# Four graph layers in one kernel: the last stages by groups of four node tiles

## The chip, the cores and the metric

The kernel runs on one core of a Trainium2 chip. The metric is the device time of one execution in microseconds (us), the median of three runs; lower is better. A profile is one further execution, recorded instruction by instruction.

## The reference

The graph has 3125 nodes with 64 features and 100,000 edges (sender, receiver, 64 edge features). Four graph networks follow each other, each on `relu(layernorm(x))` and each added to x: four attention layers; a message network; three mean-aggregating layers with batch norm; one degree-normalised layer.

```python
h = relu(layernorm(x)); x = x + attention_layers(h, src, dst)
h = relu(layernorm(x))
m = relu(relu(concat(h[src], h[dst], edges) @ mW1 + mb1) @ mW2 + mb2)
y = relu(concat(h, segment_sum(m, dst)) @ nW1 + nb1) @ nW2 + nb2
x = x + h + layernorm(y) * ln_scale + ln_offset
g = relu(layernorm(x)); outs = []
for i in range(3):
    g = (segment_sum(g[src], dst) / max(deg, 1)) @ Wl[i].T + b[i] + g @ Wr[i].T
    g = relu(gamma[i] * (g - mean(g)) * rsqrt(var(g) + 1e-5) + beta[i])   # over all nodes
    outs.append(g)
x = x + concat(outs) @ Wp.T + bp
f = relu(layernorm(x)) @ W.T + b
s = rsqrt(1 + outdegree)
x = x + (f * s + segment_sum((f * s)[src], dst)) * s / (1 + indegree)
```

## The kernel before, in words

The nodes lie in 25 tiles of 128 rows (the last has 53). An early stage counts the edges between every pair of nodes into a matrix in DRAM, `c16_d`: 25 tiles of senders, each 128 x 3125 half-precision counts, 800 KB. A segment sum over all nodes is then a matrix product of features and counts, a **pass**: for each tile of senders TensorE multiplies the features, split into bf16 parts (`hp12`, `hp3`), by the counts, over seven column groups of 512 (the seventh has 53) into seven PSUM banks. There are four passes (three layers and the last network). A flag in memory says whether the half-precision counts can be used (the "dense" way, taken here) or full-precision ones.

Five engines run their own programs in order, tied by hand-written semaphores: SyncE (SP) issues loads, GpSimd (POOL) gathers edge rows in the message stage and is idle afterwards, ScalarE (ACT) copies and rectifies, TensorE (PE) multiplies, VectorE (DVE) does the rest. `barrier` (L632) closes a phase on all five.

The stages that the diff touches, by their lines in the profile:

- *Message stage* (L1783 to L1820 on TensorE, L2576 to L2622 on VectorE): edges in 220 groups. VectorE's `receivers` (L2576) makes the one-hot rows that the first product of each group (L1797) takes. Untouched but for what stands ahead of it.
- *Node network*: for each of seven groups of four node tiles TensorE transposes (L1849), ScalarE copies (L1338), TensorE multiplies (L1852), ScalarE rectifies (L1340), TensorE multiplies again (L1857) and VectorE adds a bias (L2643). Each step waits for the one before and nothing of the next group is begun meanwhile. Then VectorE does the layernorm (`normed`, L1930 to L1950) over all 25 tiles, the scale, the offset and the additions (L2647 to L2652), and the barrier follows.
- *Start of the passes*: layernorm again, over all tiles; TensorE transposes the features (L1864), ScalarE copies them (L1346); VectorE clears two buffers (L2658, L2662) and splits the features in four operations over all tiles (`sums`, L2677 to L2683).
- *A pass* (`sums` on TensorE, L1868): products with zeros open (L1873) and close (L1887) the banks; between them the 350 products (L1882), in a loop over the ring. SP loads the count tiles (L906) into a ring of five slots; a load waits until TensorE has used the slot's tile and, in the first pass, until VectorE has also summed it along its columns for the out-degree (L2673). After the pass VectorE copies all 3125 columns (L2692, last pass L2694).
- *After a pass*: TensorE applies two weight matrices per column group (L1907, L1908); ScalarE copies with the bias (L1349); VectorE takes mean, subtracts, sums squares (L2706 to L2712); root (L1351), scale and shift; ScalarE rectifies all columns (L1353); TensorE turns 25 tiles back, with the projection beside (L1912); ScalarE and VectorE take both halves (L1355, L2723); VectorE splits the features for the next pass.
- *Ahead of the last pass*: layernorm, transposition (L1864), copy (L1358), the output product (L1917), bias, degree factors (L2731 to L2741), split.
- *End*: last pass, copy, products with the identity (L1923), three operations over all tiles (L2745 to L2749), two output DMAs (L917, L918).

SP's load of a count tile (L903 to L905) waits first for TensorE, then for VectorE:

```python
wait_reg(eng, s_ringf, layer * T + (t + 1), m_gate)
eng.wait_ge(s_rings, t + 1)
eng.dma_start(cnt[:, t % RING, 0:N], c16_d[t, :, 0:N]).then_inc(s_ring[t % RING], 16)
```

## Time and profile before

| what | value |
|---|---|
| runs, median (lowest to highest) | 4579.85 us (4579.68 to 4582.56) |
| the profiled execution, its own time | 4593.13 us |
| its span, first to last instruction | 4591.3 us |
| busy share of the span | PE 75%, DVE 62%, POOL 49%, ACT 17% |

The busy shares are means over stages with different limits, so they say little about the last 650 us, where GpSimd does nothing and the others take turns. The chain of waits follows the execution back from its last instruction: at each step to the instruction whose end released it.

### The profile page before, as it was taken

The page shows a single profiled execution, that of the slowest core. Times are in us where ns is not written, and L with a number is a line of the kernel's source. Part 1 is how long each engine was busy: PE and PEld are TensorE (multiplying, and loading weights), DVE is VectorE, ACT ScalarE, POOL GpSimd, SP SyncE. Part 2 cuts the span into 40 slices and gives each one's busy share as a digit, 9 for nine tenths or more (in the row PEclk, how much of TensorE's full clock was granted, in tenths as well). Part 3 has the DMA queues.
Part 4 walks back from the last instruction along what each step waited for, and adds up shares of the span by engine and source line. Part 5 has one row for each costly group of instructions (what it writes and reads, how often), then busy time and mean ns, then how long its engine had stood idle before and what let it go on. Part 6 is the DMA issues. An engine that isn't in the chain of part 4 may idle for free. (4 is left out here: it accounts for less than half of the span.)

```text
span 4591.3 us, 54434 instructions
## 1 busy us (share of the span) xinstructions
PE 3426.3 (75%) x14436; PEld 1757.4 (38%) x14437; DVE 2849.8 (62%) x7613; ACT 798.5 (17%) x1473; POOL 2265.1 (49%) x2223
## 2 busy tenths in 40 slices
PE   4655689888999789888888756667666676487767
PEld 2222234343334333343333344445444444333333
DVE  8787778877888688887878833333433343481121
ACT  2333100000000100001000023333333333100000
POOL 3000367756777477774777556666666666000000
PEclk6555799988999799998999867777787777587768
DMA  4555523223332233222332123333333333254324
GB/s 112 137 140 137 125 73 77 70 49 87 79 74 73 60 75 77 73 63 72 74 73 71 49 59 71 70 69 71 72 71 71 70 72 71 62 175 153 110 85 147
DMA packets 487431, 392.94 MB, mean 86 GB/s; under 512 B 304148, under 2 KB 401108, under 8 KB 486964
## 3 DMA queue, kind: packets, MB, share of 16 engines
q1 hardware_dynamic: 314804, 252.60, 20.4%
q0 software_dynamic: 69376, 76.41, 8.6%
q10 hardware_dynamic: 102912, 60.10, 5.0%
q8 instruction: 128, 2.10, 0.2%
q14 instruction: 211, 1.73, 0.1%
HBM read 314.22 MB, written 67.53 MB: 83 GB/s over the span
## 5 line engine op out<-in xcount | busy, mean ns | idle before, releaser
L998 POOL DMA_INDIRECT arena<-tab_d,sS x1284 | 1428.8, 1113 | 667.4 <-issue 365.6
L1633 PE MATMUL ps<-arena 128*65 128x512 f32 (+1 forms) x3200 | 1409.0, 586 | 133.4 <-DVE arena L2396 87.7
L2396 DVE SCALAR_TENSOR_TENSOR arena<-arena 128x512 f32<-128x512 f32 (+1 forms) x1600 | 1040.6, 712 | 231.5 <-remote 186.0
L1033 POOL DMA_INDIRECT arena<-h_d,sS x831 | 792.9, 954 | 500.0 <-issue 232.8
L1633 PEld LDWEIGHTS ps<-arena 128*65 128x65 f32 x3200 | 424.2, 142 | 869.2 <-issue 621.1
L1394 PE MATMUL ps<-arena 128*128 128x250 f16 x939 | 241.1, 397 | 182.4 <-PEq L627 182.0
L1783 PE MATMUL ps<-ident,arena 128*128 128x128 f32 x831 | 166.3, 332 | 236.6 <-DMA arena<-in_edge_attr_dram 150.6
L1800 PE MATMUL ps<-arena,W1ca 128*128 128x512 f32 (+1 forms) x440 | 312.7, 803 | 12.2 <-ACT arena L1278 6.3
L1595 PEld LDWEIGHTS ps<-arena 128*65 128x65 f32 x2568 | 199.6, 139 | 270.8 <-issue 141.0
L2123 DVE TENSOR_SCALAR arena<-arena 128x128 f16<-128x128 f16 x939 | 233.9, 249 | 78.6 <-DVEq L627 78.6
L1882 PE MATMUL ps<-arena 128*128 128x512 f16 (+1 forms) x1400 | 271.9, 354 | 2.5 <-DMA arena<-c_d 2.5
L1820 PE MATMUL ps<-W2s,arena 128*128 128x64 f32 x1662 | 272.1, 318 | 0.0
L2622 DVE TENSOR_TENSOR arena<-ps,b2b 128x256 f32<-128x256 f32 (+1 forms) x220 | 89.8, 408 | 285.2 <-DVEq L627 258.1
L1820 PEld LDWEIGHTS ps<-W2s,arena 128*128 128x128 f32 x1662 | 265.1, 241 | 2.3 <-issue 1.2
L2126 DVE TENSOR_SCALAR arena<-arena 128x250 f16<-128x250 f16 x939 | 265.3, 283 | 0.0
L2591 DVE SCALAR_TENSOR_TENSOR arena<-arena 128x256 f32<-128x256 f32 (+1 forms) x220 | 90.7, 412 | 264.9 <-issue 172.0
L1595 PE MATMUL ps<-arena 128*65 128x60 f32 (+7 forms) x2568 | 215.7, 226 | 52.5 <-DVE arena L2340 34.4
L1278 ACT ACTIVATE arena<-ps 128x512 f32<-128x512 f32 (+1 forms) x220 | 126.1, 573 | 601.2 <-ACTq L627 498.7
L1394 PEld LDWEIGHTS ps<-arena 128*128 128x128 f16 x939 | 92.6, 122 | 329.0 <-issue 310.2
L1783 PEld LDWEIGHTS ps<-ident,arena 128*128 128x128 f32 x831 | 116.5, 177 | 254.3 <-issue 253.8
L2597 DVE TENSOR_TENSOR arena<-arena 128x256 bf16<-128x256 f32 (+1 forms) x220 | 90.5, 412 | 181.4 <-issue 114.3
L1810 PE MATMUL ps<-arena 128*128 128x193 bf16 x831 | 140.2, 303 | 84.2 <-PEq L627 50.6
(321 smaller groups left out, 3475.0 us busy)
## 6 DMA issues: line engine op xcount, KB each, us to landing
arena<-c_d SPq DMA_DIRECT2D x100, 781.2 KB, 4.2
arena<-c_d SPq DMA_DIRECT2D x300, 256.0 KB
c_d<-arena ACTq DMA_DIRECT2D x15, 2500.0 KB, 10.1
arena<-in_edge_attr_dram SPq DMA_DIRECT2D x195, 128.0 KB
arena<-low_d SPq DMA_DIRECT2D x195, 126.0 KB
arena<-tab_d,sS POOLq DMA_INDIRECT x1284
arena<-c_d SPq DMA_DIRECT2D x100, 192.0 KB
c_d<-arena ACTq DMA_DIRECT2D x15, 1250.0 KB, 7.9
```

The lines of the kernel that those rows point to most:

```text
L998: eng.indirect_dma_start(out=zrow[:, b, k, :], out_offset=None, in_=tab_d, in_offset=bass.IndirectOffsetOnAxis(ap=sS[:, c:c + 1], axis=0))\
L1033: eng.indirect_dma_start(out=zin[:, b, k, D:2 * D], out_offset=None, in_=h_d, in_offset=bass.IndirectOffsetOnAxis(ap=ids, axis=0)).then_in ...
L1394: mm = eng.matmul(to, hi1h[:, q, k, :], key1h[:, q, k, :], start=(k == 0), stop=(k == VPW - 1), skip_group_check=True)
L1595: last = eng.matmul(tile_sums[:, :, a:b], zrow[:, s % ZR, k, 0:DA], wt[:, k, :, a - lo:b - lo], start=False, stop=(k0 + k == SEG[t] - 1), ...
L1633: mm = eng.matmul(acc_ps[hh][0:DA, 0:w], G[:, t, hh, :], prod[:, slot, 0:w], start=(t == 0), stop=(t == T - 1))
L1783: last = eng.transpose(zt_ps[q][:, k * P:(k + 1) * P], zin[:, b, k, :], ident[:, :])
L1800: eng.matmul(hid_ps[q][:, 0:n], W1ca[:, :], zT[:, q, 0:n], start=False, stop=True).then_inc(m_hid, 1)
L1820: mm = eng.matmul(tmsg_ps[q][:, k * D:(k + 1) * D], hidT[:, q, k * P:(k + 1) * P], W2s[:, :], start=True, stop=True)
L1882: last = eng.matmul(allT_ps[:, g:g + w], lhs, cnt[:, b, g:g + w], start=False, stop=False, skip_group_check=True)
L2123: ts = V.tensor_scalar(hi1h[:, q, k, :], iota_h, kh[:, b, k, 1:2], None, ALU.is_equal)
L2126: ts = V.tensor_scalar(key1h[:, q, k, :], iota_k, float(BANK * w), kh[:, b, k, 0:1], ALU.add, ALU.is_equal)
L2396: V.scalar_tensor_tensor(prod[:, slot, 0:w], Eb[:, gi % 2, hh, 0:w], qe[:, t, hh:hh + 1], cs, ALU.max, ALU.mult).then_inc(g_pr, 1)
```

## The change

Only the message stage's loop and what comes earlier stay as they are. In the diff's names, `chunk(c)` is a group of four node tiles and `columns_in(gi)` a group of 512 columns.

- *Node network*: two buffers for each intermediate; TensorE works on three groups at a time (transposition of group s, hidden product of s-1, output product of s-2), ScalarE and VectorE accordingly, and VectorE does bias, layernorm, scale and addition of a group at once. x + h and the offset are added ahead of the message stage.
- *Start of the passes*: layernorm and split by groups; TensorE begins the pass when the first group is split, and transposes the features inside the pass, after tiles 3, 7, 11, 15, 18, 20 and 22. GpSimd does the clearing. Ten of the 25 out-degree sums stay on VectorE (slots 0 and 2 of the ring), fifteen go to ScalarE as a copy with an accumulated output.
- *A pass*: no products with zeros; all four passes and their layers are written out instead of looped. Each column group is released by itself after the last tile.
- *After a pass*: copy, two products, bias copy, statistics, rectifying, turning back and splitting by groups. The mean is taken around the mean of the first group, and the variance from sums and squares.
- *Ahead of the last pass and at the end*: by groups; seven output DMAs. Degree factors are made after the first layer. Weight copies for all layers are made once, before the node network.

```diff
+BY_VECTOR, BY_SCALAR = (0, 2), (1, 3, 4)
+DEGREE_AFTER = (2, 4, 6)
+TURN_AT = (3, 7, 11, 15, 18, 20, 22)
```

SP's loads:

```diff
-                with eng.Fori(0, PASSES) as layer:
+                for k in range(PASSES):
                     for t in range(T):
+                        n = k * T + t - RING
+                        if n >= 0:
+                            eng.wait_ge(s_ringf, n + 1)
+                            if n < T and n % RING in BY_VECTOR:
+                                eng.wait_ge(s_rings, summed_upto(n, BY_VECTOR))
+                            if n < T and n % RING in BY_SCALAR:
+                                eng.wait_ge(s_ringa, NGR + summed_upto(n, BY_SCALAR))
                         eng.dma_start(cnt[:, t % RING, 0:N], c16_d[t, :, 0:N]).then_inc(s_ring[t % RING], 16)
```

GpSimd, after the barrier that ends the node network:

```diff
+            eng.memset(hp3[:, :, 0:D], 0.0)
+            eng.drain().then_inc(s_const, 1)
+            eng.memset(aggT[D:128, :], 0.0)
```

ScalarE, node network and first pass:

```diff
+            for step in range(NGR + 3):
+                gi, mi, li = step, step - 1, step - 3
...
+                if li >= 0:
+                    deviations_of(3 + li, li)
...
+            def sender_degree(t):
+                eng.wait_ge(s_ring[t % RING], 16 * (t // RING + 1))
+                eng.drain()
+                eng.activation(junk, cnt[:, t % RING, 0:N], ACT.Copy, accum_out=odeg[:, t:t + 1]).then_inc(s_ringa, 1)
...
+                for c in range(NGR):
+                    deviations_of(LN4 + c, c)
+                    if c in DEGREE_AFTER:
+                        sender_degree(BY_SCALAR[DEGREE_AFTER.index(c)])
```

TensorE, node network:

```diff
+            for step in range(NGR + 2):
+                gi, mi, ni = step, step - 1, step - 2
+                if gi < NGR:
+                    if gi > 1:
+                        eng.wait_ge(m_trc, 2 * NGR + gi - 1)
+                    for j, t in enumerate(tiles_of(gi)):
+                        last = eng.transpose(zt_ps[gi % 2][:, j * P:(j + 1) * P], cat[:, t, 0:2 * D], ident[:, :])
+                    last.then_inc(m_tr, 1)
+                if 0 <= mi < NGR:
+                    w = len(tiles_of(mi)) * P
+                    eng.wait_ge(m_trc, 2 * NGR + mi + 1)
+                    if mi > 1:
+                        eng.wait_ge(m_zc, mi - 1)
+                    eng.matmul(hid_ps[mi % 2][:, 0:w], nW1s[:, :], cT4[:, mi % 2, 0:w], start=True, stop=True).then_inc(m_z, 1)
+                if ni >= 0:
+                    eng.wait_ge(m_zc, ni + 1)
+                    if ni > 1:
+                        eng.wait_ge(m_z2c, ni - 1)
+                    for j, t in enumerate(tiles_of(ni)):
+                        last = eng.matmul(n2_ps[ni % 2][:, j * D:(j + 1) * D], z4[:, ni % 2, j * P:(j + 1) * P], nW2s[:, :],
+                                          start=True, stop=True)
+                    last.then_inc(m_z2, 1)
```

TensorE, a pass:

```diff
+            def sums(k, flag):
+                if 0 < k < L2:
+                    eng.wait_ge(s_xd, NGR * k)
+                    eng.wait_ge(s_backc, 2 * NGR * k)
+                if k == L2:
+                    eng.wait_ge(s_xd, NGR * (L2 + 1))
...
                 for t in range(T):
+                        if t % 4 == 0:
+                            eng.wait_ge(s_parts, NGR * k + t // 4 + 1)
+                        eng.wait_ge(s_ring[t % RING], (k * (T // RING) + t // RING + 1) * 16)
+                        for part in (hp12, hp3):
+                            for gi in range(NGR):
+                                mm = eng.matmul(allT_ps[:, columns_in(gi)], part[:, t, :], cnt[:, t % RING, columns_in(gi)],
+                                                start=(t == 0 and part is hp12), stop=(t == T - 1 and part is hp3))
+                                if t == T - 1 and part is hp3:
+                                    mm.then_inc(s_aggp, 1)
...
+                    if k == 0 and t in TURN_AT:
+                        turn_features(TURN_AT.index(t))
```

VectorE, ahead of the message stage, in the node network and in the passes:

```diff
+            V.tensor_tensor(x[:, :, :], x[:, :, :], h[:, :, :], ALU.add)
+            V.drain()
+            V.tensor_tensor(x[:, :, :], x[:, :, :], lnOb[:, :].unsqueeze(1).to_broadcast([P, T, D]), ALU.add)
             tiled = is_tiled(eng)
...
+            def deviate(k, c, rows):
+                j = chunk(c)
+                spread = [P, len(tiles_of(c)), D]
+                V.tensor_reduce(stat[:, j], rows, AX.X, ALU.add)
+                V.drain()
+                V.tensor_scalar(stat[:, j], stat[:, j], 1.0 / D, None, ALU.mult)
+                V.drain()
+                V.tensor_tensor(xc[:, j, :], rows, stat[:, j].unsqueeze(2).to_broadcast(spread), ALU.subtract)
+                V.drain()
+                V.tensor_tensor(sq[:, j, :], xc[:, j, :], xc[:, j, :], ALU.mult)
+                V.drain()
+                V.tensor_reduce(stat[:, j], sq[:, j, :], AX.X, ALU.add)
+                V.drain()
+                V.tensor_scalar(stat[:, j], stat[:, j], 1.0 / D, 1e-5, ALU.mult, ALU.add).then_inc(s_var, 1)
+                eng.wait_ge(s_std, k)
+                V.reciprocal(rstd[:, j], std[:, j])
+                V.drain()
+                V.tensor_tensor(sq[:, j, :], xc[:, j, :], rstd[:, j].unsqueeze(2).to_broadcast(spread), ALU.mult)
+                V.drain()
...
+            for gi in range(NGR):
...
+                deviate(3 + gi, gi, y[:, j, :])
+                V.tensor_tensor(sq[:, j, :], sq[:, j, :], lnSb[:, :].unsqueeze(1).to_broadcast([P, n, D]), ALU.mult)
+                V.drain()
+                V.tensor_tensor(x[:, j, :], x[:, j, :], sq[:, j, :], ALU.add)
...
+            def layer_rows(k, c):
+                j = chunk(c)
...
+                V.tensor_tensor(x[:, j, :], x[:, j, :], tiles_ps[:, j, D:2 * D], ALU.add).then_inc(s_xd, 1)
+                if k < L2 - 1:
+                    eng.wait_ge(s_backc, 2 * NGR * k + 2 * c + 2)
+                    V.tensor_tensor(xc[:, j, :], tab[:, j, :], hp12[:, j, 0:D], ALU.subtract)
+                    V.drain()
+                    lower_parts(c)
...
+            def output_features(c):
+                j = chunk(c)
+                eng.wait_ge(s_y, NGR * L2 + c + 1)
+                V.tensor_tensor(y[:, j, :], tiles_ps[:, j, 0:D], b3b[:, :].unsqueeze(1).to_broadcast([P, len(tiles_of(c)), D]), ALU.add)\
+                 .then_inc(s_xd, 1)
+                V.drain()
+                V.tensor_tensor(tab[:, j, :], y[:, j, :], dinv[:, j].unsqueeze(2).to_broadcast([P, len(tiles_of(c)), D]), ALU.mult)
+                V.drain()
+                parts(c)
...
+            def feature_scales(k):
+                shift = bns[:, 2, 1:2]
+                for gi in range(NGR):
+                    j = columns_in(gi)
+                    w = j.stop - j.start
+                    eng.wait_ge(s_yc, NGR * k + gi + 1)
+                    if gi == 0:
+                        V.tensor_reduce(bns[:, 2, 0:1], yT[:, j], AX.X, ALU.add)
+                        V.drain()
+                        V.tensor_scalar(shift, bns[:, 2, 0:1], 1.0 / w, None, ALU.mult)
+                        V.drain()
+                    V.tensor_scalar(yT[:, j], yT[:, j], shift, None, ALU.subtract)
+                    V.drain()
+                    V.tensor_reduce(bns[:, 0, gi:gi + 1], yT[:, j], AX.X, ALU.add)
+                    V.tensor_tensor_reduce(out=squares[:, 0:w], in0=yT[:, j], in1=yT[:, j], scale=1.0, scalar=0.0,
+                                           op0=ALU.mult, op1=ALU.add, accum_out=bns[:, 1, gi:gi + 1])
+                    V.drain()
+                V.tensor_reduce(bnst[:, 0:2], bns[:, 0:2, :], AX.X, ALU.add)
+                V.drain()
...
+            def later_stages(flag):
+                mine = [t for t in range(T) if not flag or t % RING in BY_VECTOR]
+                for c in range(NGR):
+                    normed_rows(LN4 + c, c)
+                    V.tensor_copy(tab[:, chunk(c), :], h[:, chunk(c), :])
+                    V.drain()
+                    parts(c)
+                    if flag and c in DEGREE_AFTER[0:2]:
+                        sender_degree(mine[DEGREE_AFTER.index(c)], flag)
+                for t in mine[2 if flag else 0:]:
+                    sender_degree(t, flag)
...
+                for k in range(L2):
+                    keep_sums(k, flag)
+                    feature_scales(k)
+                    for c in range(NGR):
+                        layer_rows(k, c)
+                        if k == L2 - 1:
+                            normed_rows(LN4 + NGR + 1 + c, c)
+                            if c:
+                                output_features(c - 1)
+                    if k == 0:
+                        degree_factors(flag)
+                output_features(NGR - 1)
+                keep_sums(L2, flag)
```

Here `deviate` is a layernorm of one group: five operations on the group, tiny ones between them, one trip to ScalarE for the root. `parts` is the split in four operations (`lower_parts` its last two), `output_features` a bias, a factor and `parts`, `feature_scales` a subtraction, a sum and a sum of squares per column group and then some ten tiny operations.

## Rows read from the trace of the kernel before

**Rows 1.** Chain of waits in order of time: start us, us, what (x instructions).
```profile
3940.32 1.13 PE ps L1849 x4
...
4000.97 1.82 DVE stat L1931
...
4030.46 73.02 DVE odeg L2673 x22
...
4113.59 3.43 DVE arena L2692
...
4181.36 2.78 PE ps L1873 x7
4184.14 67.11 PE ps L1882 x350
...
4252.62 3.43 DVE arena L2692
...
4391.97 3.42 DVE arena L2692
...
4493.48 2.78 PE ps L1873 x7
...
4565.66 3.42 DVE arena L2694
```
**Rows 2.** Timeline of SP, the last output DMA: start us, us to landing.
```profile
4585.56 2.81 SPq L918 DMA_DIRECT2D out_dram<-x  x1
```
**Rows 3.** Groups by shape, last 650 us: count | busy us, mean ns | idle before, releaser.
```profile
L1907 PE MATMUL ps<-arena,wst 128*64 128x512 f32 x36 | 34.4, 1057 | 18.5 <-DVE arena L2692 18.5
...
L1912 PE MATMUL ps<-iw,arena 64*128 64x128 f32 x150 | 33.0, 420 | 48.8 <-ACT arena L1353 48.8
...
L1353 ACT ACTIVATE arena<-arena,bnst 64x3125 f32<-64x3125 f32 x3 | 9.0, 2993 | 2.0 <-DVEq L2721 2.0
...
L2643 DVE TENSOR_TENSOR arena<-ps,nb2b 128x256 f32<-128x256 f32 x6 | 2.5, 424 | 35.7 <-PE ps L1857 35.7
...
L1948 DVE TENSOR_SCALAR h<-arena 128x1600 f32<-128x1600 f32 x2 | 2.0, 994 | 0.2
```
**Rows 4.** Timeline of VectorE in the layernorm ahead of the passes.
```profile
4006.92 1.82 DVE L1939 TENSOR_REDUCE stat<-arena 128x25 f32<-128x1600 f32 x1
4008.82 0.18 DVE L1941 TENSOR_SCALAR stat<-stat 128x25 f32<-128x25 f32 x1
...
4009.36 0.32 DVE L1943 RECIPROCAL rstd<-std 128x25 f32<-128x25 f32 x1 [0.36 <-ACT std L1062]
```
**Rows 5.** Timeline of TensorE in the node network, one group.
```profile
3946.74 1.06 PE L1849 MATMUL ps<-ident,arena 128*128 128x128 f32 x4
...
3948.48 2.07 PE L1852 MATMUL ps<-arena,nW1s 128*128 128x512 f32 x2 [0.69 <-ACT arena L1338]
...
3951.34 1.97 PE L1857 MATMUL ps<-nW2s,arena 128*128 128x64 f32 x8 [0.78 <-ACT arena L1340]
```
**Rows 6.** Timeline of VectorE at the start of the message stage.
```profile
2674.95 0.62 DVE L2576 TENSOR_SCALAR arena<-arena,pmod 126x512 bf16<-126x512 f16 x2 [4.44 <-DVEq L627]
```
**Rows 7.** Count-tile loads (L906), all 100 of them.
```profile
DMA to landing us min/median/max: 4.0/4.2/11.0
```
**Rows 8.** Windows: stretch, us, busy (instructions) of PE, PEld, DVE, ACT, POOL, clock, DMA.
```profile
4117.00:4141.00 24.00, 23.57 (x28) 4.01 (x28) 0.00 (x1) 0.24 (x1) 0.00 (x0) 0.50 0.34 142
...
4181.30:4184.00 2.70, 2.64 (x8) 1.00 (x9) 0.00 (x0) 0.00 (x0) 0.00 (x0) 0.50 0.00 0
...
4188.00:4252.60 64.60, 64.58 (x340) 29.61 (x337) 0.00 (x0) 0.00 (x0) 0.00 (x0) 1.00 0.88 298
```
**Rows 9.** Page: its first line, and the queues that fetch code (packets, MB, share).
```profile
span 4591.3 us, 54434 instructions
...
q8 instruction: 128, 2.10, 0.2%
q14 instruction: 211, 1.73, 0.1%
```

More of the change, by code:

```diff
@@ L77, with summed_upto @@
 PASSES = L2 + 1
+BY_VECTOR, BY_SCALAR = (0, 2), (1, 3, 4)
+DEGREE_AFTER = (2, 4, 6)
+LN4 = 3 + NGR
+TURN_AT = (3, 7, 11, 15, 18, 20, 22)
+def summed_upto(t, slots):
+    return sum(1 for u in range(t + 1) if u % RING in slots)
 def groups_of(t):
@@ L1056, in _ @@
             barrier(eng, 3)
+            eng.memset(hp3[:, :, 0:D], 0.0)
+            eng.drain().then_inc(s_const, 1)
+            eng.memset(aggT[D:128, :], 0.0)
+            eng.drain().then_inc(s_const, 1)
         @block.scalar
@@ L1334, in _ @@
                 edges_tiled()
-            for gi in range(NGR):
-                w = len(tiles_of(gi)) * P
-                eng.wait_ge(m_tr, NGR + gi + 1)
-                eng.activation(cT4[:, 0:w], zt_ps[gi % 2][:, 0:w], ACT.Copy).then_inc(m_trc, 1)
-                eng.wait_ge(m_z, gi + 1)
-                eng.activation(z4[:, 0:w], hid_ps[gi % 2][:, 0:w], ACT.Relu, bias=nb1c[:, 0:1]).then_inc(m_zc, 1)
-            deviations(3)
-            barrier(eng, 3)
-            deviations(4)
-            eng.wait_ge(s_trall, 1)
@@ new lines, in _ @@
+            dense = is_dense(eng)
+            with eng.If(dense == 1):
+                for c in range(NGR):
+                    deviations_of(LN4 + c, c)
+                    if c in DEGREE_AFTER:
+                        sender_degree(BY_SCALAR[DEGREE_AFTER.index(c)])
+                for t in range(RING):
+                    if t in TURN_AT:
+                        keep_turned(TURN_AT.index(t))
+                for t in range(RING, T):
+                    if t in TURN_AT:
+                        keep_turned(TURN_AT.index(t))
+                    if t % RING in BY_SCALAR:
+                        sender_degree(t)
@@ L1361, in _ @@
+            for c in range(NGR):
+                deviations_of(LN4 + NGR + 1 + c, c)
+                eng.wait_ge(s_trall, NGR + c + 1)
+                eng.activation(hTall[:, c * BANK:c * BANK + len(tiles_of(c)) * P],
+                               tiles_ps[0:D, chunk(c), :].rearrange("p t n -> p (t n)"), ACT.Copy).then_inc(s_hTc, 1)
         @block.tensor
@@ L1902, in _ @@
-            transpose_features(1)
-            with eng.Fori(0, L2) as layer:
-                sums(layer)
-                for g in range(0, N, BANK):
-                    w = min(BANK, N - g)
-                    eng.matmul(allT_ps[0:D, g:g + w], wst[:, 0, :], aggT[:, g:g + w], start=True, stop=False)
-                    last = eng.matmul(allT_ps[0:D, g:g + w], wst[0:D, 1, :], hTall[:, g:g + w], start=False, stop=True)
-                last.then_inc(s_y, 1)
-                wait_reg(eng, s_hTall, layer + 1, m_gate)
-                for t in range(T):
-                    last = eng.matmul(tiles_ps[:, t, :], hTall[:, t * P:(t + 1) * P], iw[:, :], start=True, stop=True)
-                last.then_inc(s_back, 1)
-                wait_reg(eng, s_xd, layer + 1, m_gate)
@@ L1926, in _ @@
+            dense = is_dense(eng)
+            with eng.If(dense == 1):
+                later_stages(True)
+            with eng.If(dense == 0):
+                later_stages(False)
         @block.vector
@@ L2638, in _ @@
             V.drain().then_inc(s_invd, 1)
+            eng.wait_ge(s_wT, 1)
+            for k in range(L2):
+                for j in range(2):
+                    V.tensor_copy(wst[j * D:(j + 1) * D, k, :], wT[:, k, :])
+                V.tensor_copy(iw[:, k, 0:D], ident[0:D, 0:D])
+                V.tensor_copy(iw[:, k, D:2 * D], wT[:, 6 + k, :])
+            for j in range(2):
+                V.tensor_copy(wst[j * D:(j + 1) * D, L2, :], ident[0:D, 0:D])
+            V.memset(bns[:, :, :], 0.0)
@@ L2668, in sender_degrees @@
-            def sender_degrees(flag):
-                ring = RING if flag else 2
-                for t in range(T):
-                    b = t % ring
-                    eng.wait_ge(s_ring[b], 16 * (t // ring + 1))
-                    V.tensor_reduce(odeg[:, t:t + 1], (cnt if flag else cnt32)[:, b, 0:N], AX.X, ALU.add).then_inc(s_rings, 1)
+                V.drain()
+                deviate(3 + gi, gi, y[:, j, :])
+                V.tensor_tensor(sq[:, j, :], sq[:, j, :], lnSb[:, :].unsqueeze(1).to_broadcast([P, n, D]), ALU.mult)
@@ L2696, in _, with keep_sums @@
-            eng.wait_ge(s_invb, 16)
-            with eng.Fori(0, L2) as layer:
-                for k in range(2):
-                    V.tensor_copy(wst[k * D:(k + 1) * D, 0, :], wT[:, bass.ds(layer, 1), :].rearrange("p o d -> p (o d)"))
-                V.tensor_copy(wst[0:D, 1, :], wT[:, bass.ds(layer + 3, 1), :].rearrange("p o d -> p (o d)"))
-                V.tensor_copy(iw[:, D:2 * D], wT[:, bass.ds(layer + 6, 1), :].rearrange("p o d -> p (o d)"))
-                V.tensor_copy(bnst[:, 4:5], bnc[:, 0, bass.ds(layer, 1)])
+            def keep_sums(k, flag):
+                r = 128 if flag else D
+                for gi in range(NGR):
+                    j = columns_in(gi)
+                    eng.wait_ge(s_aggp, NGR * k + gi + 1)
+                    if k < L2:
+                        V.tensor_tensor(aggT[0:r, j], allT_ps[0:r, j], invd_b[0:r, j], ALU.mult).then_inc(s_aggT, 1)
+                    else:
+                        V.tensor_copy(aggT[0:r, j], allT_ps[0:r, j]).then_inc(s_aggT, 1)
```

356 lines of the change are left out of this document (188 added, 168 removed).

## Prediction

> **What bounds the kernel now.** I read the page first for the shares, then the chain of waits for the last 650 us, because nearly all of the diff lies there, then windows for the clock, then groups and the timeline for the cost of one operation. In the chain [rows 1] the reader is to see that from 3940.3 on one engine works while the others wait: each operation covers all 25 node tiles, and the next engine starts when it ends. The node network with its layernorm and additions takes 3940.32 to 4000.97, 60.7 us. From there to the first copy of sums (4113.59) it is 112.6: layernorm and splitting take 29.5, then VectorE's 25 sender sums (73.02 / 22 = 3.32 each, 83 us) outlast TensorE's pass. A later pass costs 71.3 (4181.36 to 4252.62), of which 67.1 are the sums and the rest products with zeros. Between passes lie 67.8 (4113.59 to 4181.36; the next layer takes the same), and ahead of the last pass 101.5 (4391.97 to 4493.48). The end, from 4565.66 to the output's landing at 4588.4 [rows 1, 2], takes 22.7.
>
> The unit of the new kernel is an operation on four tiles. VectorE's 128x256 takes 0.42 [rows 3], the 128x1600 1.82 [rows 1]; by the slope between them 512 columns take 0.69. The gap to a dependent operation is 0.08 (from the end of L1939 to L1941, [rows 4]), so 0.50 and 0.77. One operation on 25 tiles costs 1.9, in seven groups 3.3: grouping costs VectorE 1.4 per operation and pays only where another engine works meanwhile. A tiny operation is 0.18 + 0.08, and the trip to ScalarE for the root 0.36 (end of L1941 to L1943, [rows 4]). A layernorm of a group is thus 5 x 0.50 + 3 x 0.26 + 0.36 = 3.6.
>
> **Node network.** Before, TensorE's three steps of a group (1.06 + 2.07 + 1.97 = 5.1, [rows 5]) wait twice for ScalarE, 6.4 a group, and VectorE starts its layernorm when all are through. After, TensorE fills the waits with other groups. The first group reaches VectorE after three transpositions, two hidden products and its own output product, 9.3. From there TensorE needs 5.1 a group and VectorE 0.5 (bias) + 3.6 + 2 x 0.5 = 5.1: matched. 9.3 + 6 x 5.1 + 3.0 for the one-tile group + 0.3 for the barrier = 43.2. **Gain 17.5.** The root stands behind a later group's rectifying in ScalarE's queue, under 1 us for the first group. The weight copies that leave the layer loop (14 and a clearing, some 4 us) lie in VectorE's first 9.3; if TensorE ran twice as fast they would still fit.
>
> **The two moved additions.** x + h and the offset now stand on VectorE ahead of the edge stage, 2 x 1.9. Queued behind them are the first receiver one-hots, for which TensorE and then the edge groups wait. VectorE idles 4.44 there, in its sequencer [rows 6], which can run beside the second addition. Bounds 0 and 3.7; I take 1, since the sequencer's idle covers most. **Loss 1.**
>
> **First pass.** A group's features need 3.6 + 0.33 + 0.33 + 4 x 0.5 = 6.3 (0.33 estimated from the 0.99 of L1948 on 1600 columns, [rows 3]), so TensorE starts at 7 instead of 29.5, with 0.7 estimated for loading the flag. Then the ring of five count tiles decides, because SP's queue is in order and each load waits for TensorE and for a sum. Tile 0 is summed by VectorE after three groups: 0.7 + 18.9 + 3.3 = 22.9, and a load takes 4.2 to land [rows 7], so tile 5 comes at 27. Tile 2 is summed two groups later: 22.9 + 12.6 + 3.3 = 38.8, so tile 7 comes at 43, with tiles 8 and 9 behind it in SP's queue. Tile 4 is summed by ScalarE only after the root of the seventh group (about 47): 3.3 and 4.2 put tile 9 at 54.5. From then TensorE is the bound: 16 tiles x 2.68 (67.11 / 25, [rows 1]) and five turned groups inside the pass (3.1, estimated: half a node-network transposition's 1.06 each at twice the clock, and a restart): 100.5 against 112.6. **Gain 12.** ScalarE's sum of 3125 columns isn't in the trace; the nearest rows are its own 2.99 [rows 3] and VectorE's 3.32. I take 3.3, nearer the second as a readout is added; between the ends the pass moves under 1. The fifteen (50 us) lie beside the pass. GpSimd's two clearings lie beside the first groups; even at 10 us they'd be over before the first copy of sums.
>
> **Layers 0 and 1.** The first copied group releases TensorE after 0.7 instead of 3.4. The products remain, 12 x 1.91 (34.4 / 18, [rows 3]) and 53 columns, 23.4, TensorE the bound: VectorE's statistics need 1.9 a group (0.50, 0.62, 0.77) against 3.8. After the last come the 53-column rest and the small statistics, 5. Then ScalarE's first group 0.6, four products back 1.76 (33.0 / 75 = 0.44 a tile, [rows 3]) and a copy 0.5; VectorE needs 0.42 + 3 x 0.5 a group, and TensorE may start the next pass only when the seventh group's addition has emptied PSUM: 2.9 + 6 x 2.0 + 1.1 = 16. Sum 45.1 against 67.8, twice. **Gain 45.**
>
> **Last layer.** 0.7 + 23.4 + 5, then per group on VectorE an addition 0.5, layernorm and rectifying 3.9, and for the group before 2 x 0.5 + 2.0: 7.4. That is 2.5 + 4.4 + 5 x 7.4 + 6.2 + 3 = 53, the 3 being the last group's way through TensorE. Sum 82 against 101.5. The other engines have under 3.5 a group and lie beside. **Gain 19.5.**
>
> **Passes and end.** The zero products go: a later pass becomes 67.1 and what its slow start costs. The granted clock is 1.2 GHz when a pass begins and 2.4 in its course [rows 8]; seven zero products took 2.78 at the start [rows 1], and now real ones lose half of that, 1.4. **Gain 2.8 x 3 = 8.4.** At the end seven copies (4.3), then three operations a group on VectorE (8.9, TensorE's products beside them), then the landing 2.8 [rows 2]: 16. **Gain 7.**
>
> **Sum.** 17.5 - 1 + 12 + 45 + 19.5 + 8.4 + 7 = 108.4. The profiled execution took 4593.1 (its span 4591.3), so its like would take 4484.7. The median of the runs, 4579.85, is 13.3 below it; the same gain gives **4471**.
>
> **Rivals.** (a) *TensorE's clock rises.* In the products the clock stays at 1.2 GHz though TensorE is busy 23.57 of 24.00 us [rows 8]. If closer work lifted it in products and node network, VectorE would be the bound there: 20 instead of 29 a layer, 6 less in the network, some 5 in the rest, about 40 in all: 4431. Against it is the same row, of the same products without gaps. The Trainium skill (TensorE: Matmul & The Clock Gate, Part 1: The HAM clock gate) says that activity releases the throttle; by the page the time would be 4431, by the row 4471, and the trace disagrees with the page here. Chance 0.09.
>
> (b) *Grouped operations cost more.* Some 300 VectorE operations now stand on the path; 0.1 more on each (a turn in ScalarE's queue, GpSimd beside it) is 30: 4501. For it: most are short, with a drain. Against it: the 0.08 of the rows. Chance 0.10.
>
> (c) *Slower: code supply.* The passes were a loop; now 350 products and as many weight loads stand in line four times. The run fetched 339 packets of code for 54434 instructions [rows 9], 161 each, so 700 need 4.4, four passes 17.4. The place is TensorE's queue in the passes, where count loads fill the DMA engines. If each fetch stalled TensorE as long as the slowest count load (11.0, [rows 7]), that is 191 us: 4662, slower. It decides from 108.4 / 17.4 = 6.2 us a fetch. Against it: fetches can come ahead of use in code without jumps, and the long idle of rows 6 is at a branch. The Trainium skill (Runtime: NRT & Kernel Launch, Instruction fetch mechanics) says so too: straight code is fetched ahead, taken branches stall. Rows 6 agrees with the second; no row here shows the first at this rate. Chance 0.03.
>
> (d) *The change doesn't do what it says*: a queue in order ties the groups so that network and first pass gain nothing, 29.5 less: 4500, still faster; it shares (b)'s chance.
>
> **How the numbers follow.** Forecast 0.78, (a) 0.09, (b) with (d) 0.10, (c) 0.03. The range takes in (b) and most of the way to (a), 4438 to 4502; the unknown costs bounded above (edge stage 0 to 3.7, sums, clearings) move it by 5. A measurement of this kernel can tell about 0.2%, 9 us, from no change. Only (c) and the unforeseen can lose 108: faster 0.95, same 0.02, slower 0.03.
>
> **What would show it.** Right: node network near 43 from its first transposition to the barrier; the first copy of sums near 100 later, with TensorE idle before tiles 5, 7 and 9 for a late count load; 45 between the next passes, products still at 0.50; passes near 68.5; 82 ahead of the last pass, VectorE busy throughout. Wrong: idle of TensorE's sequencer inside a later pass (c), 1.00 in the products (a), VectorE's gaps above 0.1 throughout (b).

## The result, and the profile after

The kernel became faster: 4428.11 us (median of 8 runs, 4423.29 to 4436.27) against 4581.2 (8 runs, 4577.49 to 4591.1), a ratio of 0.9667 with a 95% interval of 0.9656 to 0.9678. Forecast were 4471 and a range of 4438 to 4502: the sign was right, and the time fell below the range, to where rival (a) had put it (4431). The profiled execution took 4435.29, its span is 4433.5.

First the chain of waits of the changed kernel, as in [rows 1] (start us, us, what, x instructions).

```profile
3934.08 1.97 PE ps L1935 x8
...
4023.56 11.92 PE ps L1976 x56
...
4072.36 1.04 PE ps L2003 x2
...
4090.40 0.82 ACT arena L1429
...
4106.67 69.24 PE ps L1976 x350
4176.02 1.07 PE ps L2003 x2
...
4210.20 68.63 PE ps L1976 x350
...
4350.87 67.17 PE ps L1976 x344
4418.07 2.48 DVE arena L2866 x4
```

The stretches that the prediction named lie between such rows; the first layernorm of the passes starts at 4000.97 before and 3972.64 after, the first copies of sums at 4071.12, 4174.83, 4277.75 and 4418.07, the last row above. Each gain is the difference of two stretches.

| stretch | before, us | after, us | gain | forecast gain |
|---|---|---|---|---|
| node network, to the first layernorm of the passes | 60.7 | 38.6 | 22.1 | 17.5 |
| first pass, to its first copy of sums | 112.6 | 98.5 | 14.1 | 12 |
| layer 0, to the next pass | 67.8 | 35.6 | 32.2 | 22.7 |
| layer 1, to the next pass | 67.5 | 35.4 | 32.2 | 22.7 |
| last layer, to the last pass | 101.5 | 73.1 | 28.4 | 19.5 |
| three later passes, together | 215.3 | 202.9 | 12.3 | 8.4 |
| end, from the first copy to the end of the span | 25.6 | 15.4 | 10.2 | 7 |

They add up to 151.5. The spans differ by 157.8; the other 6.2 lie ahead of the network (3940.32 against 3934.08). When the network starts moves between executions of one kernel: 3934.08 here and 3958.30 when the same kernel ran again. Single stretches repeat to some tenths in that repetition, so the experiments are read from the network's first transposition to the end of the span: 499.4 here, 499.6 in the repetition, 651.0 before. The network alone moves more: in the nine executions shown below and here that leave it as it is, it takes 38.6 to 40.1, and the longer, the later in it the granted clock rises (3.1 us after its first transposition here, 6.1 in the longest).

Where the forecast failed is in the windows of the changed kernel (columns as in [rows 8]).

```profile
3934.10:3937.60 3.50, 3.50 (x12) 2.40 (x13) 2.69 (x17) 1.20 (x2) 0.00 (x0) 0.56 0.36 3
3937.60:3950.10 12.50, 10.04 (x62) 7.00 (x60) 8.26 (x24) 5.69 (x11) 0.00 (x0) 1.00 0.02 0
3950.10:3971.10 21.00, 4.37 (x20) 3.58 (x20) 16.36 (x52) 2.14 (x8) 0.00 (x0) 0.52 0.25 79
4072.30:4085.00 12.70, 12.55 (x28) 2.65 (x28) 11.63 (x27) 4.69 (x8) 0.00 (x0) 1.00 0.35 122
4091.20:4102.40 11.20, 11.04 (x50) 10.74 (x50) 5.99 (x16) 8.06 (x19) 0.00 (x0) 0.50 0.00 0
...
4110.00:4174.00 64.00, 64.00 (x333) 29.42 (x332) 0.00 (x0) 0.00 (x0) 0.00 (x0) 0.99 0.84 287
```

The clock column (behind POOL) is 1.00 in the products of layer 0 (fourth line), which take 12.7 us where [rows 8] had them at 0.50 for 24 and the forecast at 23.4. It is 1.00 in the busiest part of the node network too, and 0.50 still in the products back (fifth line). The last line is a later pass: TensorE is busy 64.00 of 64.00 us.

TensorE's timeline where the pass ends shows what differs from before (idle before an instruction, and who ended it, in brackets).

```profile
4070.81 1.28 PE L1976 MATMUL ps<-arena 128*128 128x512 f16 x6
4072.36 1.04 PE L2003 MATMUL ps<-arena,wst 128*64 128x512 f32 x2 [0.27 <-issue]
4073.34 1.07 PE L2004 MATMUL ps<-arena,wT 64*64 64x512 f32 x2
...
4297.88 11.03 PE L2009 MATMUL ps<-iw,arena 64*128 64x128 f32 x50 [6.36 <-ACT arena L1429]
4308.85 1.06 PE L2015 MATMUL ps<-ident,h 128*64 128x128 f32 x4
```

The first product starts 0.27 us behind the pass and a pair of records takes 1.0. Before, TensorE stood idle first, through VectorE's copy and in layer 0 through its last sums too, and a pair took 1.9 (the first products of layers 0 and 1):

```profile
4117.15 1.94 PE L1907 MATMUL ps<-arena,wst 128*64 128x512 f32 x2 [11.34 <-DVE arena L2692]
...
4256.18 1.74 PE L1907 MATMUL ps<-arena,wst 128*64 128x512 f32 x2 [3.60 <-DVE arena L2692]
4257.85 1.97 PE L1908 MATMUL ps<-arena,wst 64*64 64x512 f32 x2
```

In the changed kernel the products back come after 6.36 us of idle, and run at half speed. The question for the runs was whether the pause ahead of the products is the cause, or the new code.

### The profile page after: what moved, and what is told of

It is laid out like the page before. It is cut to its first block and busy times, and to the rows that moved or that the text cites. A ratio compares the mean times of both kernels' runs of the same rounds, so it can differ in the third digit from the quotient of the medians.

```text
span 4433.5 us, 54598 instructions
## 1 busy us (share of the span) xinstructions
PE 3353.7 (76%) x14380; PEld 1730.4 (39%) x14381; DVE 2844.8 (64%) x8007; ACT 860.5 (19%) x1594; POOL 2268.0 (51%) x2225
## 5 line engine op out<-in xcount | busy, mean ns | idle before, releaser
L1062 POOL DMA_INDIRECT arena<-h_d,sS x831 | 793.7, 955 | 505.6 <-issue 233.6
L1976 PE MATMUL ps<-arena 128*128 128x512 f16 (+1 forms) x1400 | 282.9, 364 | 40.5 <-DVEq L2804 19.5
L1478 PEld LDWEIGHTS ps<-arena 128*128 128x128 f16 x939 | 92.3, 121 | 330.3 <-issue 311.6
```

The costliest lines, as they stand in the source:

```text
L1062: eng.indirect_dma_start(out=zin[:, b, k, D:2 * D], out_offset=None, in_=h_d, in_offset=bass.IndirectOffsetOnAxis(ap=ids, axis=0)).then_in ...
L1478: mm = eng.matmul(to, hi1h[:, q, k, :], key1h[:, q, k, :], start=(k == 0), stop=(k == VPW - 1), skip_group_check=True)
L1976: mm = eng.matmul(allT_ps[:, columns_in(gi)], part[:, t, :], cnt[:, t % RING, columns_in(gi)], start=(t == 0 and part is hp12), stop=(t == ...
```

## The experiments

Ten variants ran in three groups, beside runs of the kernel before (medians of 4593, 4585 and 4622 in the three), and the changed kernel once more in the last. "Stretch" is the time from the network's first transposition to the end of the span, from one profiled execution of each; the medians are of 4 to 10 runs, of two for the four float32 matmuls.

| run | stretch, us | against after | median, ratio to before (95%) |
|---|---|---|---|
| wait for all copies | 538.9 | +39.4 | 4465.0, 0.9732 (0.9700 to 0.9765) |
| the same, pause filled | 513.6 | +14.2 | 4446.5, 0.9691 (0.9659 to 0.9722) |
| the same, four float32 matmuls | 524.9 | +25.4 | 4495.2, 0.9720 (0.9672 to 0.9769) |
| kernel before, pause filled | 627.7 | 23.3 under before | 4572.3, 0.9950 (0.9929 to 0.9970) |
| network in turn | 508.4 | +9.0 | 4447.2, 0.9703 (0.9662 to 0.9744) |
| additions back | 505.6 | +6.1 | 4450.4, 0.9692 (0.9648 to 0.9736) |
| sums early | 480.8 | -18.6 | 4414.4, 0.9619 (0.9588 to 0.9650) |
| fill ahead of products back | 497.3 | -2.1 | 4440.1, 0.9683 (0.9649 to 0.9716) |
| sums early and fill | 474.1 | -25.3 | 4400.1, 0.9599 (0.9561 to 0.9636) |
| the same, more fill | 475.8 | -23.6 | 4445.1, 0.9627 (0.9597 to 0.9657) |
| changed kernel again | 499.6 | +0.2 | 4466.3, 0.9664 (0.9635 to 0.9694) |

**Does the pause cost the clock?** The pause of before was put back, by the wait alone.

```diff
-    for gi in range(NGR):
-        eng.wait_ge(s_aggT, NGR * k + gi + 1)
+    eng.wait_ge(s_aggT, NGR * (k + 1))
+    for gi in range(NGR):
         eng.matmul(allT_ps[0:D, columns_in(gi)], wst[:, k, :], aggT[:, columns_in(gi)], start=True, stop=False)
```

> The changed kernel, but TensorE waits for all seven copied groups of sums before its first product, as the kernel before did. Theory H (hold): the products do not raise TensorE's clock, they keep the 2.4 GHz that the pass left, because the first copied group comes 0.27 us after the pass; a pause of some 3.4 us loses it. Then the products take 1.9 each instead of 1.0, the granted clock in them is 0.50, and each of the three layers costs 3.2 (later start) + 9.6 (13 products of half the speed, less what VectorE hid) more: about 4466 against 4428. Rival N (new code): the products are fast because of how they are now written (straight-line, weights of all layers prepared). Then they stay at 1.0 each and the layers cost only the 3.2: about 4438.

TensorE's timeline of that run in layer 0, and the window of its products:

```profile
4065.89 1.55 PE L2003 MATMUL ps<-arena,wst 128*64 128x512 f32 x2 [2.97 <-DVE arena L2864]
4067.38 1.97 PE L2004 MATMUL ps<-arena,wT 64*64 64x512 f32 x2
4069.27 1.97 PE L2003 MATMUL ps<-arena,wst 128*64 128x512 f32 x2
...
4065.80:4088.00 22.20, 22.11 (x24) 3.34 (x24) 9.65 (x22) 3.42 (x5) 0.00 (x0) 0.51 0.09 33
```

After 2.97 us of idle the pair takes 1.9 again, and the granted clock over the products is 0.51, with TensorE busy 22.11 of 22.20 us. The first pair still takes 1.55: the clock was 1.00 through the pause itself and fell some 0.4 us into the products. In layer 1 of the kernel before it fell within the first pair too (1.74, then 1.97). From first copy to next pass the layers take 48.1, 47.7 and 85.2 instead of 35.6, 35.4 and 73.1. The code is the changed kernel's, so theory N falls.

The same wait, with work for TensorE in the pause:

```diff
+    for _ in range(18):
+        eng.matmul(bank(7)[:, 0:BANK], hp12[:, 0, :], hp12[:, 0:4, :].rearrange("p t c -> p (t c)"),
+                   start=True, stop=True)
     eng.wait_ge(s_aggT, NGR * (k + 1))
```

> As the run that waits for all seven groups, but in the pause TensorE runs 18 idle matmuls of 512 columns into an unused PSUM bank (18 x 0.21 = 3.8 us). Theory H: the clock stays at 1.00, the products take 1.0 each although all copies came first, and the layers cost only the later start, 3.2 to 4 each: about 4438 to 4440. Rival G (the group-by-group release itself makes them fast): products at 1.9, about 4466, as without the idle matmuls.

```profile
4053.87 4.06 PE L2002 MATMUL ps<-arena 128*128 128x512 bf16 x18
4057.86 1.07 PE L2006 MATMUL ps<-arena,wst 128*64 128x512 f32 x2
4058.86 1.07 PE L2007 MATMUL ps<-arena,wT 64*64 64x512 f32 x2
```

The products are at 1.0, though they come after all copies. The layers take 39.4, 39.4 and 77.2. The difference of the two runs, 8.6, 8.3 and 8.0, is the clock's alone: 25 us in three layers. What is left to the release by groups is 3.9 to 4.0 a layer, the length of the pause. Rival G falls.

**Does it hold in the kernel before?** The same 18 matmuls went there, between each pass and the wait for the copy, and nothing else was touched.

```diff
     eng.drain().then_inc(s_aggp, 1)
+    for _ in range(18):
+        eng.matmul(bank(7)[:, 0:BANK], hp12[:, 0, :], hp12[:, 0:4, :].rearrange("p t c -> p (t c)"),
+                   start=True, stop=True)
     wait_reg(eng, s_aggT, k + 1, m_gate)
```

> The kernel before, with the same 18 idle matmuls between each pass and the wait for the copied sums; nothing else is changed. Theory H: the products of the three layers fall from 1.9 to about 1.0 each, 10.7 a layer, and the 25 products behind the last pass from 9.8 to 5.8: 4580 - 32 - 4 = 4544 with the clock at 1.00 in the products. Rival N: products stay at 1.9 and 0.50, 4580 (no change, as the idle matmuls lie in a pause).

Two places of TensorE's timeline, the end of the first pass and of the second:

```profile
4112.12 4.15 PE L1901 MATMUL ps<-arena 128*128 128x512 bf16 x18 [0.81 <-issue]
4122.73 1.94 PE L1910 MATMUL ps<-arena,wst 128*64 128x512 f32 x2 [6.46 <-DVE arena L2695]
...
4259.29 4.05 PE L1901 MATMUL ps<-arena 128*128 128x512 bf16 x18
4263.26 1.07 PE L1910 MATMUL ps<-arena,wst 128*64 128x512 f32 x2
```

From copy to next pass, layer 1 falls from 67.5 to 57.0 and the last layer from 101.5 to 92.3, and the time from the last copy to VectorE's last operation from 19.4 to 16.4. Layer 0 keeps its 67.8: there VectorE's sums outlast the pass, the idle matmuls run out, and 6.46 us of idle follow. Theory H is right in mechanism and too high in size: it asked for 36, the stretch gained 23.3 and the medians 21. Of what is missing 10.7 is layer 0, for I had forgotten that the first pass ends with a wait of its own. That miss is a control: the same matmuls with a pause behind them bring nothing.

**What brings the clock back?** In [rows 8], and in the first run above, the products don't in over 20 us. The first run was repeated with four float32 matmuls of another shape behind its wait.

```diff
     eng.wait_ge(s_aggT, NGR * (k + 1))
+    for _ in range(4):
+        eng.matmul(bank(7)[:, 0:BANK], ident[:, :], x[:, 0:8, :].rearrange("p t d -> p (t d)"), start=True, stop=True)
```

> As the run that waits for all seven groups (clock lost in the pause), with four idle float32 matmuls of 128x128 weights on 512 columns between the wait and the first product. The question is whether other float32 work brings the clock back where the products did not in 24 us. Theory A (the products are the exception): the clock rises during the four or soon after, the products run at 1.0 and a layer takes 48.1 + 6 to 7.6 - 9.6, some 45. Theory B (after a pause float32 matmuls do not bring it back at all; it takes a pass): products at 1.9, a layer 48.1 + 7.6 = 55.7.

Its windows: the end of the pass, the four matmuls, the products.

```profile
4086.00:4091.40 5.40, 5.40 (x29) 2.34 (x26) 0.97 (x2) 5.14 (x4) 0.00 (x0) 1.00 0.95 352
4094.30:4099.60 5.30, 5.23 (x9) 2.09 (x9) 0.00 (x0) 0.00 (x0) 0.00 (x0) 0.68 0.44 153
4099.60:4112.20 12.60, 12.57 (x29) 2.65 (x28) 8.94 (x20) 3.91 (x6) 0.00 (x0) 1.00 0.00 0
```

The clock rises within the 5.3 us of the four, and the products behind them keep it. Theory A holds: the layers take 43.5, 43.4 and 79.5, 4 to 6 less than with the wait alone although TensorE does more. Float32 as such is not what leaves the clock down; these products are work that keeps the higher level and was not seen to bring it back. Why they don't is open.

**The node network in turn.** TensorE and ScalarE take one group after the other; VectorE is left alone.

```diff
-    for step in range(NGR + 2):
-        gi, mi, ni = step, step - 1, step - 2
+    for gi in range(NGR):
         ...
+        eng.wait_ge(m_trc, 2 * NGR + gi + 1)
         ...
+        eng.wait_ge(m_zc, gi + 1)
```

> The changed kernel, but TensorE and ScalarE take the groups of the node network one after the other (transposed, hidden, output, then the next group), as before; VectorE's layernorm by groups stays. Theory P (the pipeline keeps TensorE busy enough to run at 2.4 GHz, and hides ScalarE): the clock falls to 0.50, a group takes 6.4 on TensorE as before, VectorE's 4.8 is no longer the bound, and the network takes 6 x 6.4 + 3.5 + 4 = 46 instead of 37.8, 8 more. Rival V (VectorE's layernorm by groups is all of the gain): the steps in turn still end within 4.8 a group and the network stays at 38 to 39.

Windows as in the first three lines of the changed kernel's:

```profile
3928.30:3931.80 3.50, 2.81 (x6) 1.19 (x6) 2.69 (x17) 0.60 (x1) 0.00 (x0) 0.50 0.39 3
3931.80:3944.30 12.50, 9.56 (x29) 5.85 (x28) 6.37 (x18) 2.67 (x5) 0.00 (x0) 0.50 0.03 0
3944.30:3965.30 21.00, 15.82 (x46) 9.31 (x45) 12.12 (x35) 4.92 (x11) 0.00 (x0) 0.50 0.24 78
```

The clock is 0.50 throughout, as it is before; network and first pass take 145.8 instead of 137.0, 8.8 more. Pipelined, TensorE was busy 3.50 of the first 3.50 us and then ran at 1.00; in turn it was busy 2.81 of them. Theory P holds to a microsecond, and V falls. How much of the 8.8 is the clock's and how much the overlap's this run doesn't separate, as it takes away both.

**The additions back in the network.**

```diff
-    V.tensor_tensor(x[:, :, :], x[:, :, :], h[:, :, :], ALU.add)
-    V.drain()
-    V.tensor_tensor(x[:, :, :], x[:, :, :], lnOb[:, :].unsqueeze(1).to_broadcast([P, T, D]), ALU.add)
     ...
+    V.tensor_tensor(x[:, j, :], x[:, j, :], h[:, j, :], ALU.add)
+    V.drain()
+    V.tensor_tensor(sq[:, j, :], sq[:, j, :], lnOb[:, :].unsqueeze(1).to_broadcast([P, n, D]), ALU.add)
```

> The changed kernel, but the additions of the old features and of the layernorm's offset go back from the start of the message stage into the network's groups. Theory: VectorE is the network's bound, so two more operations of 0.50 a group put 6 to 7 on the network (37.8 to 44.5), and the message stage starts 1 to 2 earlier, measured from VectorE's last operation ahead of it: 4 to 6 more in all. Rival: ScalarE or TensorE is the bound of the network; then it grows by under 2 and the kernel gains what the message stage saves.

Network and first pass take 144.3, 7.3 more, so VectorE is the network's bound. From the start of VectorE's last operation ahead of the message stage, the additions aside, to the first one-hots it is 4.7 here, as before (4.7), and 6.6 in the changed kernel. The median is higher than this explains: the network started at 3949.1 in the profiled execution, 15 later than in the changed kernel's, and that lies in earlier stages.

**The ring in the first pass.** This is TensorE's first pass in the changed kernel:

```profile
3993.44 2.83 PE L1976 MATMUL ps<-arena 128*128 128x512 f16 x14
4000.01 8.16 PE L1976 MATMUL ps<-arena 128*128 128x512 f16 x28 [3.74 <-DMA arena<-c_d]
4015.16 4.76 PE L1976 MATMUL ps<-arena 128*128 128x512 f16 x14 [6.98 <-DMA arena<-c_d]
4022.53 1.03 PE L1958 MATMUL ps<-ident,h 128*64 128x128 f32 x4 [2.61 <-ACT arena L1394]
```

The idle stands before tile 5 and tile 7, as forecast. The third wait of the forecast, before tile 9, isn't there; the third stop is a transposition that waits for ScalarE's copy of the group before, which stood behind a sum in ScalarE's queue. The sums were put earlier in both queues.

```diff
+    early = ((0,), (2,), (5, 7), (10, 12), (15,), (17,), (20, 22))
     ...
-        if flag and c in DEGREE_AFTER[0:2]:
-            sender_degree(mine[DEGREE_AFTER.index(c)], flag)
-    for t in mine[2 if flag else 0:]:
-        sender_degree(t, flag)
+        if flag:
+            for t in early[c]:
+                sender_degree(t, flag)
     ...
+    order = ("r0", 1, 3, "r1", 4, "k0", "r2", 6, 8, "k1", 9, "r3", 11, 13, "k2", 14, "r4", 16, 18, "k3",
+             "r5", 19, "k4", 21, "r6", "k5", 23, "k6", 24)
```

Here r is a root, k a copy of a turned group, a number the tile summed by ScalarE.

> The changed kernel with the sender sums of the first pass put elsewhere in the queues of VectorE (tile 0 after group 0, 2 after 1, 5 and 7 after 2, 10 and 12 after 3, then 15, 17, 20 and 22) and ScalarE (tiles 1 and 3 after the first root, 4 after the second, and so on); nothing is computed otherwise. Theory R (the ring of five tiles and the late sums hold TensorE in the first pass): the idle of 3.7 and 7.0 before tiles 5 and 7 goes, and the first copy of sums comes 79 to 86 after the network's barrier instead of 99.2: 13 to 20 less in all. Rival D (the loads themselves come too slowly while all engines are busy): TensorE waits as long for the loads, and under 5 is gained. Rival W (VectorE's and ScalarE's 25 sums and seven groups of layernorm, some 80, become the bound): first copy at 88 to 95, 4 to 11 less.

```profile
3983.29 12.31 PE L1973 MATMUL ps<-arena 128*128 128x512 f16 x56 [19.55 <-DVEq L2801]
3995.44 0.60 PE L1955 MATMUL ps<-ident,h 128*64 128x128 f32 x4
3995.88 10.85 PE L1973 MATMUL ps<-arena 128*128 128x512 f16 x56
4006.57 0.60 PE L1955 MATMUL ps<-ident,h 128*64 128x128 f32 x4
```

No idle is left, and network and first pass fall from 137.0 to 117.9, 19.1 less. Theory R holds; D and W fall. The first pass alone falls by 20.4 (98.5 to 78.1), more than the 13.3 of idle that went: behind the waits the products were slower too, 28 in 8.16 and 14 in 4.76, where here 56 take 10.85.

**Idle matmuls ahead of the products back.** The same kind of work went into TensorE's pause of 6.36 us there.

```diff
+    for _ in range(28):
+        eng.matmul(bank(7)[:, 0:BANK], hp12[:, 0, :], hp12[:, 0:4, :].rearrange("p t c -> p (t c)"),
+                   start=True, stop=True)
     for t in range(T):
         if t % 4 == 0:
             eng.wait_ge(s_hTall, NGR * k + t // 4 + 1)
```

> The changed kernel, with 28 idle matmuls (6.0 us) in TensorE's pause of 6.4 us between the products and the products back, where the clock is lost. Theory H: the 25 products back run at 1.00 and take 5.5 instead of 11.0; but VectorE with 1.75 a group is then the bound of that stretch, so 16.3 becomes 14.5 to 15.5 and the kernel gains 2 to 5 in all: 4423 to 4426. Rival: products back stay at 0.50 whatever goes ahead (small tiles of 128 columns do not hold the clock): 4428, no change.

```profile
4285.06 5.85 PE L2012 MATMUL ps<-iw,arena 64*128 64x128 f32 x50 [0.20 <-ACT arena L1429]
4290.84 0.63 PE L2018 MATMUL ps<-ident,h 128*64 128x128 f32 x4
```

The 25 products back take 5.85 instead of 11.03. In layers 0 and 1 that is worth nothing (35.6 and 35.4, as without; the 0.8 to 1.8 a layer that were expected did not come), because VectorE with its 1.75 a group is the bound there already. In the last layer it is worth 4.8 (68.4 for 73.1): there the first group's transposition stands behind all 25 products in TensorE's queue. Of that the stretch keeps 2.1, as the passes were up to 0.8 longer and network and first pass 1.1.

The two edits together:

> The sums put early and the 28 idle matmuls ahead of the products back, together. If both gains stand in different stretches they add: 13 to 20 from the first pass and 8 from the layers (as the trace of the run with idle matmuls has it: 1.0, 1.1 and 5.9 a layer), 21 to 28 less than the changed kernel over the same stretch, from the network's first transposition to the end.

They take 474.1, 25.3 less than the changed kernel, the sum of 19.9 in network and first pass and 4.7 in the last layer, nearly. The 8 that were expected of the layers were misread: the run with idle matmuls alone gives 0, 0 and 4.8. By its ratio to the kernel before (0.9561 to 0.9636) this version is faster than the changed kernel (0.9656 to 0.9678), though the two did not run beside each other.

And with more of it, behind the products back:

```diff
             mm.then_inc(s_back, 1)
+    if k < L2 - 1:
+        for _ in range(30):
+            eng.matmul(bank(7)[:, 0:BANK], zeros16[:, 0:P], zeros16[:, :], start=True, stop=True)
```

> The version with early sums and idle matmuls ahead of the products back, with 30 more idle matmuls (6.4 us) behind the products back of layers 0 and 1, where TensorE waits 9.6 for the last group's addition. Theory: passes 2 and 3 begin at 2.4 GHz instead of 1.2 and each gains up to 1 (67.2 to 66.5); over the whole 1 to 2 less than without, too little for the medians to show. Rival: the pause of 3 us that is left loses the clock again, no change.

The later passes took 67.5, 67.5 and 68.2, against 67.3, 67.2 and 67.7 without: no gain. After 2.99 us of idle the granted clock is 0.66 as a mean over the first 3.4 us of the second pass and 0.88 over the next 4.4: the pass begins at 1.00, as the theory has it, and falls to 0.50 some 1.1 us in, before it rises again. Without the fill, after 9.56, the two means were 0.54 and 1.00. It ran beside the changed kernel on one chip, 4445.1 against 4466.3.

The control, with no edit:

> The changed kernel again, on the same chip as the combined version, as its control: 4428 within 15, and from the network's first transposition to the end 499 within 3.

Its stretch is 499.6, and each part of it within 0.1 of the changed kernel's. Its median missed the expected 4428 within 15: it lies 38 higher, as that of the kernel before does by 40 on this chip; the ratios agree (0.9664 and 0.9667).

## Why the prediction was wrong, point by point

**The step that failed** is one row read too far. Rival (a) was given 0.09 because "in the products the clock stays at 1.2 GHz though TensorE is busy 23.57 of 24.00 us", "of the same products without gaps". The row shows that the products don't raise the clock. It doesn't show that they can't run at 2.4 GHz: they begin after TensorE stood still, for 11.34 us in layer 0, which the row shows, and for 3.60 in the next, where the pass ahead ran at 1.00 [rows 8]. The change takes that pause away, and the forecast itself said so ("The first copied group releases TensorE after 0.7 instead of 3.4"), but priced it as 2.7 us of time and not as a state handed over. So the term of 23.4 for the products was nearly twice too large: they took 12.6. The first two runs price the state: 8.6, 8.3 and 8.0 a layer.

The Trainium skill (TensorE: Matmul & The Clock Gate, Part 1: The HAM clock gate) says that throttled is the default and activity releases it. The passes, the pipelined network and the four float32 matmuls agree; the products, busy 22.11 of 22.2 us at 0.51, don't, and only in keeping the level do they behave as the page has it. The time that I gave for the page's rule, 4431, was 3 off, and that is in part luck: in the products the clock did not rise, as rival (a) had it, but was kept. Of the 42 us by which the stretch gained more than forecast, the runs put 25 on the clock in the layers; 4.6 lie in the network, where no run separates the clock from the overlap; some 12 are the smaller terms below, each a little better than forecast. Without these the time would have been some 4441 by this sum, within the range.

**Terms.** *Layers*: 45.1 was forecast and 35.6 came; 9.5 over, of which the runs put 8.6 on the clock. The forecast had TensorE as the bound of the products; with the clock kept it is VectorE's statistics, at 1.92 a group. From scale to pass it is 16.3 (forecast 16). *Last layer*: 82 against 73.1, the same products; the part behind them was forecast at 53 and took 53.9. *Network*: 43.2 against 38.6 to the layernorm. The clock brings the first group to VectorE after 5.7 (3939.82) instead of 9.3, and VectorE's group takes 4.78 (from one L2790 to the next, 3944.61 to 3949.39) instead of 5.1. *First pass*: 100.5 against 98.5, with the waits before tiles 5 and 7 where they were forecast and the one before tile 9 missing; the run with early sums shows that the ring and the late sums were their cause; ScalarE's sum took 2.81 and a readout of 0.19, for the 3.3 taken. *Passes*: 68.5 against 68.2, 67.6 and 67.2. *End*: VectorE's last operation ends 12.5 after the first copy instead of 19.4, a gain of 6.9 where the forecast had 4.3 + 8.9 = 13.2, some 6; 3.3 more come from the span's last part, 2.9 instead of 6.2, in which before the whole output and now only the last groups are on their way. *Moved additions*: 1 lost by forecast; the first one-hots come 1.9 later, the fifth 0.6 (26.5 instead of 25.9 after the start of VectorE's last operation ahead of them, the additions aside), and the run with the additions back shows 7.3 bought for it.

**The other rivals.** (b) falls: VectorE's operation on four tiles is 0.42 and the gap 0.08 in the network, as in [rows 3, 4]. (c) falls by two rows of the page after and by the pass busy 64.00 of 64.00 us: 356 packets of code against 339 [rows 9]. The 17 more are what (c) had reckoned (17.4); the stall that it feared at each did not come.

```profile
q8 instruction: 137, 2.24, 0.2%
q14 instruction: 219, 1.79, 0.1%
```

(d) falls by the network and the first pass. The range failed with the chance of (a): with 25 us in three layers and, by estimate, some 4 in the network hanging on one state, it should have reached 4431.

## What to carry to other kernels

A clock, like any state, is read with what came just before: ask of a slow stretch not only how busy it is but whether its engine stood still ahead of it, for the fall can come only after the pause, in the work itself. Where a change closes a pause, price the stretch behind it at both levels. An order by groups pays twice when it keeps an engine from stopping between two stages; where it can't, idle matmuls in the pause gave back in the kernel before 23 us of the stretch, 0.5% by the medians, for 18 instructions a pass. In a ring with loads in order, put the reader that frees a slot as early in its queue as the loads need it: 19 us here, with the same work, a third of it speed that the waits had cost behind them.

## What was not expected of the hardware

The float32 products kept 2.4 GHz through 12.7 us when they came 0.27 us behind a pass, and were not seen to win it back in 22.2 us of being 22.11 busy; four float32 matmuls of 128x128 weights did so within 5.3. Idle of 2.97 us ahead of the products was enough to lose it, though it fell only some 0.4 us into them, and after 2.99 ahead of a pass it fell 1.1 us into the pass. VectorE's cast of a group to bf16, and its copy in float32 too (L2907), took 0.29 to 0.30 where its additions of the same size took 0.42, and one operation of four columns took 1.29 instead of 0.17 (L2775, 3974.91) while GpSimd cleared two buffers beside it; that this is the cause was not tried.
